# Head shares turned by transposes and summed by small products, with a new order of the work on every engine

### Which function is being tuned?

```python
# layer 0, per token: xn = layernorm(x)
f = xn @ W.T + b;  s = softmax(f f^T + distance) f
g = silu(shared(xn) + sum over the top 2 of 8 experts of score * expert(xn));  x = x + s * g
# layer 1, h = 16 heads of d = 8
w = (xn @ Wqkv.T) by heads
logits = sum(w_normed**2 over d) * temp       # w normed over the tokens
Pi = softmax(logits over the heads)
Pi_norm = Pi / (sum(Pi over the tokens) + 1e-8)
dots = einsum('bhn,bhnd->bhd', Pi_norm, w * w);  attn = 1 / (1 + dots)
out = -(w * Pi) * attn @ Wout.T + bout
g = silu(xn + 0.3 * (expert chosen by the last token)(xn) @ Wo ...);  x = x + out * g
```

### Which lines change?

`spread` no longer multiplies by 129 columns. Two transposes turn the shares, and two products with a stationary matrix of ones sum the 16 unexpanded shares of each token tile over the tokens into 16 columns, the same on every partition. VectorE multiplies these by the head mask and sums them, which leaves each partition the sum of its own head. The calls on the engines stand in a new order, with other PSUM buffers and other explicit waits.

```diff
+        SPT = sb("SPT", [128, 2, 16])
...
             def spread(b, k, free=None, n=0):
                 for i in range(2):
-                    m = e.matmul(PS[k][:, i * 129:(i + 1) * 129], PXP[c % 2][:, h, i * 128:(i + 1) * 128], C[:, 0:129], start=True, stop=True)
+                    e.matmul(PS[k][:, 256:272], ONE[:, 0:128], LG[:, c, 2 * h + i, :], start=i == 0, stop=i == 1)
+                for i in range(2):
+                    m = e.transpose(PS[k][:, i * 128:(i + 1) * 128], PXP[c % 2][:, h, i * 128:(i + 1) * 128], ident)
                 m.then_inc(p_sp, 1)
...
-                return PS[k][:, 0:258].rearrange("p (i n) -> p i n", i=2)
+                return PS[k][:, 0:256].rearrange("p (i n) -> p i n", i=2)
...
-                e.tensor_reduce(SPI[:, b:b + 1], pi(k)[:, :, 128], AX, ALU.add).then_inc(s_vec, v.up())
+                e.tensor_tensor_reduce(SPT[:, b % 2, :], PS[k][:, 256:272], c_("head"), 1.0, 0.0, ALU.mult, ALU.add, SPI[:, b:b + 1]).then_inc(s_vec, v.up())
```

The orders, in some places (SyncE's queue of DMA issues, TensorE, VectorE):

```diff
             copy_w1()
+            store_b()
             ends()
...
-            store_w2(3)
             fetch(67)
             fetch(68)
             fetch(69)
             fetch(70)
+            store_w2(1)
+            store_w2(2)
+            store_w2(3)
...
             turn_in(1, 5)
-            up(0, 6)
-            up(1, 7)
-            features(2, 0)
+            gate(1, 6)
+            turn_in(2, 7)
+            turn_f(0, 0)
+            features(2, 1)
...
+            features(12, 4)
+            features(13, 0)
+            features(14, 3)
+            features(15, 2)
+            up(7, 4)
+            up(8, 5)
             best(1)
             second(1)
-            up(10, 1)
+            up(9, 3)
+            up(10, 2)
+            positions(1, 1)
             up(11, 3)
-            positions(1, 6)
+            experts()
```

More of the change, by code:

```diff
@@ new lines, in _ @@
+            gate(4, 0, s_ft, 3)
+            features(6, 1, s_sg, 3)
+            features(7, 3)
+            down(0, 2)
+            ranks(0, 4, s_xt, 5)
+            gate(5, 5, s_sg, 4)
+            features(8, 0, s_sg, 5)
+            features(9, 1, s_f, 7)
+            turn_f(3, 3)
+            gate(6, 2, s_sh, 1)
+            fuse_b(3, s_ft, 4)
+            up(2, 4, s_places, 1)
+            up(3, 0, s_f, 9)
+            turn_f(4, 1)
+            up(4, 4, s_hh, 3)
+            down(1, 0)
+            turn_in(5, 1, s_ft, 5)
@@ new lines, in _ @@
+            gate(15, 3)
+            unit_rows(2, s_sg, 14)
+            turn_f(7, 0, s_sh, 6)
+            up(14, 1, s_sg, 15)
+            down(6, 5)
+            up(15, 4)
+            down(7, 3, s_sg, 16)
+            scores(2, 2, s_experts, 1)
+            scores(3, 0, s_ft, 8)
+            turn_p(0, 1)
+            turn_p(1, 5, s_sh, 7)
+            scores(4, 4)
+            mix(0, 7, s_nm, 1)
+            turn_p(2, 6, s_nm, 2)
+            scores(5, 2, s_nm, 3)
+            mix(1, 3, s_sh, 8)
@@ new lines, in _ @@
+            turn_p(3, 1)
+            mix(2, 0, s_nm, 4)
+            turn_p(4, 4, s_nm, 5)
+            mix(3, 5)
+            turn_p(5, 6)
+            mix(4, 7, s_s, 1)
+            scores(6, 2, s_nm, 6)
+            scores(7, 3, s_s, 2)
+            mix(5, 1)
+            scores(8, 0, s_s, 3)
+            turn_p(6, 4)
+            scores(9, 5, s_s, 4)
+            turn_p(7, 6)
+            scores(10, 7, s_s, 5)
+            mix(6, 2, s_nm, 7)
+            mix(7, 3, s_nm, 8)
+            scores(11, 0, s_nm, 9)
@@ new lines, in _ @@
+            scores(12, 1, s_s, 6)
+            turn_p(8, 4)
+            scores(13, 5, s_nm, 10)
+            turn_p(9, 6)
+            mix(8, 7, s_nm, 11)
+            turn_p(10, 2, s_s, 7)
+            scores(14, 3, s_s, 8)
+            turn_p(11, 0, s_nm, 12)
+            mix(9, 4)
+            turn_p(12, 1, s_nm, 13)
+            mix(10, 6)
+            turn_x(0, 7, s_s, 9)
+            turn_p(13, 5, s_nm, 14)
+            scores(15, 2)
+            turn_x(1, 3, s_nm, 15)
+            gate_up(0, 4, s_s, 10)
@@ new lines, in _ @@
+            gate_up(1, 0, s_pt, 12)
+            gate_up(2, 1, s_pt, 13)
+            turn_x(2, 6, s_s, 11)
+            mix(11, 7)
+            mix(12, 3, s_xg, 2)
+            gate_up(3, 2, s_nm, 16)
+            down_e(0, 4)
+            down_e(1, 0)
+            gate_up(4, 1, s_hhe, 3)
+            down_e(2, 7, s_s, 12)
+            down_e(3, 5, s_pt, 14)
+            turn_x(3, 3, s_s, 13)
+            gate_up(5, 6, s_xg, 3)
+            gate_up(6, 2)
+            gate_up(7, 4, s_ys, 1)
+            down_e(4, 0, s_ys, 2)
@@ new lines, in _ @@
+            down_e(13, 7)
+            gate_up(15, 6, s_ys, 11)
+            down_e(14, 1)
+            gate_up(16, 5, s_ys, 12)
+            down_e(15, 4, s_ys, 13)
+            gate_up(17, 2)
+            turn_x(5, 3)
+            down_e(16, 7, s_ys, 14)
+            gate_up(18, 0)
+            down_e(17, 1, s_ys, 15)
+            gate_up(19, 6)
+            down_e(18, 4, s_ys, 16)
+            gate_up(20, 5)
+            down_e(19, 2)
+            turn_x(6, 3)
+            gate_up(21, 7, s_ys, 17)
@@ new lines, in _ @@
+            down_e(20, 1, s_ys, 18)
+            gate_up(22, 0)
+            down_e(21, 4, s_ys, 19)
+            gate_up(23, 6)
+            down_e(22, 2, s_ys, 20)
+            gate_up(24, 5)
+            turn_x(7, 3)
+            down_e(23, 1, s_ys, 21)
+            gate_up(25, 7)
+            down_e(24, 4, s_ys, 22)
+            gate_up(26, 0)
+            gate_up(27, 2, s_ys, 23)
+            gate_up(28, 6)
+            turn_x(8, 3)
+            down_e(25, 5)
+            down_e(26, 1, s_ys, 24)
@@ new lines, in _ @@
+            gate_up(29, 4, s_ys, 25)
+            down_e(27, 7)
+            down_e(28, 0)
+            gate_up(30, 2)
+            down_e(29, 3, s_xg, 9)
+            fuse(0, 5, s_ys, 26)
+            turn_x(9, 6)
+            down_e(30, 1, s_ys, 27)
+            gate_up(31, 7, s_ys, 28)
+            gate_up(32, 4)
+            gate_up(33, 0, s_ys, 29)
+            gate_up(34, 3, s_ys, 30)
+            down_e(31, 2)
+            down_e(32, 5, s_fz, 1)
+            turn_x(10, 1, s_ys, 31)
+            down_e(33, 6, s_xg, 10)
@@ new lines, in _ @@
+            down_e(34, 7)
+            gate_up(35, 4)
+            gate_up(36, 0)
+            gate_up(37, 2, s_ys, 32)
+            down_e(35, 3)
+            gate_up(38, 5, s_ys, 33)
+            gate_up(39, 6, s_ys, 34)
+            gate_up(40, 7, s_ys, 35)
+            down_e(36, 1)
+            turn_x(11, 4)
+            down_e(37, 0)
+            down_e(38, 3, s_ys, 36)
+            gate_up(41, 2)
+            gate_up(42, 5)
+            down_e(39, 1, s_ys, 37)
+            down_e(40, 6)
@@ new lines, in _ @@
+            turn_x(12, 4, s_xg, 12)
+            down_e(41, 0, s_ys, 38)
+            gate_up(43, 3, s_ys, 39)
+            down_e(42, 7)
+            gate_up(44, 2)
+            gate_up(45, 1, s_ys, 40)
+            down_e(43, 5)
+            gate_up(46, 6, s_ys, 41)
+            down_e(44, 0, s_ys, 42)
+            down_e(45, 4, s_xg, 13)
+            gate_up(47, 7, s_ys, 43)
+            down_e(46, 3)
+            gate_up(48, 2)
+            gate_up(49, 5, s_ys, 44)
+            turn_x(13, 1)
@@ new lines, in _ @@
+            turn_p(14, 0, s_ys, 45)
+            turn1(0, 4, s_ys, 46)
+            down_e(47, 6)
+            gate_up(50, 7)
+            gate_up(51, 3, s_ys, 47)
+            gate_up(52, 2, s_hhe, 49)
+            turn_x(14, 1)
+            down_e(48, 5, s_hhe, 50)
+            down_e(49, 4, s_xt1, 1)
+            gate_up(53, 0, s_pt, 15)
+            down_e(50, 6, s_ys, 48)
+            down_e(51, 7)
+            gate_up(54, 1, s_xg, 15)
+            gate_up(55, 5, s_ys, 49)
+            down_e(52, 3)
@@ new lines, in _ @@
+            turn_x(15, 4, s_ys, 50)
+            gate_up(56, 2)
+            turn1(1, 6, s_ys, 51)
+            down_e(53, 0)
+            down_e(54, 7, s_ys, 52)
+            gate_up(57, 3, s_ys, 53)
+            gate_up(58, 1)
+            down_e(55, 5)
+            turn1(2, 2, s_hhe, 57)
+            down_e(56, 0, s_ys, 54)
+            gate_up(59, 7, s_ys, 55)
+            down_e(57, 5, s_ys, 56)
+            down_e(58, 3)
+            choose1(0, 6)
+            fuse(1, 1)
+            down_e(59, 0, s_ys, 57)
@@ new lines, in _ @@
+            gate_up(60, 2)
+            gate_up(61, 5, s_ys, 58)
+            choose2(0, 7)
+            gate_up(62, 4)
+            turn_x(16, 3, s_ys, 59)
+            fuse(2, 6)
+            down_e(60, 0, s_ys, 60)
+            down_e(61, 7, s_neg, 1)
+            gate_up(63, 2)
+            down_e(62, 5)
+            gate_up(64, 1, s_fz, 2)
+            fuse(3, 4)
+            gate_up(65, 3)
+            proj(0, 6, s_fz, 3)
+            proj(1, 0, s_ys, 61)
+            gate_up(66, 7, s_ys, 62)
@@ new lines, in _ @@
+            gate_up(67, 5, s_ys, 63)
+            down_e(63, 2)
+            down_e(64, 1)
+            mix(13, 4, s_fz, 4)
```

(292 more changed lines are left out.)

1232 lines of the change are left out of this document (381 added, 851 removed).

### Where does the old version spend its time?

One profiled execution on the slowest core, in us unless ns is written; L12 is line 12 of the kernel. 1 busy time (PEld: TensorE's weight loads), 2 busy tenths in 40 slices (PEclk: granted clock), 3 DMA queues, 4 the chain that ended last, 5 costly groups with the idle time before them and its releaser, 6 DMA issues.

```text
span 375.8 us, 7084 instructions
## 1 busy us (share of the span) xinstructions
PE 300.9 (80%) x2038; PEld 259.0 (69%) x2038; DVE 219.1 (58%) x831; ACT 210.3 (56%) x491; POOL 145.7 (39%) x167
## 2 busy tenths in 40 slices
PE   7999647763402269999979998998989999799995
PEld 5667435442301159999978987897987987688894
DVE  4999502970130048674424433787745996768896
ACT  2885230511000076695445544586959999959992
POOL 2105774067777400005555455646554232102010
PEclk9999977995655559999989999999999999769999
DMA  7980111022122150001214434432314721323044
GB/s 232 331 313 28 52 57 36 1 78 72 50 77 65 51 143 33 2 3 51 64 47 130 117 85 111 147 119 78 106 49 99 258 71 37 103 58 88 3 139 140
DMA packets 29013, 35.00 MB, mean 93 GB/s; under 512 B 4632, under 2 KB 22178, under 8 KB 28720
## 3 DMA queue, kind: packets, MB, share of 16 engines
q1 hardware_dynamic: 24656, 26.09, 24.2%
q0 software_dynamic: 4320, 8.47, 6.7%
HBM read 21.93 MB, written 14.12 MB: 96 GB/s over the span
## 4 chain that ended last, share of the span: by engine, by line
PE 67%; another core or an unknown queue 18%; DVE 6%; issue 4%; ACT 3%; DVEq 0%; POOL 0%; ACTq 0%; POOLq 0%
PE PS L575 15%; PE PS L583 9%; PE PS L667 5%; PE PS L654 4%; PE PS L546 4%; PE PS L526 3%; PE PS L510 2%; PE PS L633 2%; PE PS L478 2%; PE PS L504 2%; PE PS L536 2%; PE PS L561 2%; PE PS L610 2%; PE PS L518 2%
## 5 line engine op out<-in xcount | busy, mean ns | idle before, releaser
L2402 POOL DMA_INDIRECT yc_scratch<-YS,XS x71 | 72.2, 1016 | 116.0 <-ACT YS L1954 99.6
L575 PE MATMUL PS<-XG,XT 128*128 128x128 f32 x568 | 70.3, 276 | 0.0
L575 PEld LDWEIGHTS PS<-XG,XT 128*128 128x128 f32 x568 | 66.6, 192 | 0.4 <-issue 0.2
L1315 DVE COPY XT<-WE 128x512 f32 x71 | 30.9, 443 | 53.7 <-PE PS L575 47.5
L583 PE MATMUL PS<-WE,HHE 128*128 x284 | 44.3, 287 | 10.4 <-DVE HHE L1303 7.0
L2386 POOL DMA_INDIRECT xs_scratch<-XA,POS x32 | 32.3, 1010 | 40.4 <-issue 40.4
L583 PEld LDWEIGHTS PS<-WE,HHE 128*128 128x128 f32 x284 | 37.2, 194 | 15.2 <-issue 14.5
L1947 ACT ACTIVATE EP<-PS 128x256 f32<-128x256 f32 x71 | 26.0, 385 | 32.3 <-PE PS L575 25.6
L2386 POOL DMA_INDIRECT xs_scratch<-XB,POS x32 | 31.2, 976 | 9.8 <-issue 9.8
L526 PE MATMUL PS<-FT 128*128 128x256 f32 x64 | 19.0, 433 | 19.3 <-issue 19.3
L1954 ACT ACTIVATE YS<-PS,XS 128x128 f32<-128x128 f32 x71 | 25.3, 372 | 10.7 <-PE PS L583 9.3
(11 more groups left out here) (219 smaller groups left out, 640.8 us busy)
## 6 DMA issues: line engine op xcount, KB each, us to landing
XS<-xs_scratch SPq DMA_DIRECT2D x71, 65.0 KB
XB<-yc_scratch SPq DMA_DIRECT2D x8, 512.0 KB, 4.6
WE<-in_we SPq DMA_DIRECT2D x1, 3072.0 KB, 14.2
X<-in_x SPq DMA_DIRECT2D x8, 256.0 KB, 5.0
out<-X SPq DMA_DIRECT2D x8, 256.0 KB, 2.2
S<-wf_scratch SPq DMA_DIRECT2D x7, 257.0 KB
XB<-wf_scratch SPq DMA_DIRECT2D x6, 257.0 KB
yc_scratch<-YS,XS POOLq DMA_INDIRECT x71
```

The lines of the kernel that those rows point to most:

```text
L575: m = e.matmul(PS[k][:, f * 128:(f + 1) * 128], WC[:, u % 4, f * 128:(f + 1) * 128], XG[:, g % 2, j * 128:(j + 1) * 128], start=True, stop ...
L1315: e.tensor_copy(WC[:, u % 4, :], WE[:, bass.ds(reg[u // 4][u % 4], 512)]).then_inc(s_wc, 1)
L2402: e.indirect_dma_start(out=yc, out_offset=bass.IndirectOffsetOnAxis(ap=XS[:, g % 4, j, 128:129].bitcast(U32), axis=0), in_=YS[:, u % 8, :] ...
```

### How fast was the old version?

| what | before |
|---|---|
| time, median of 3 (lowest to highest) | 377.88 us (377.15 to 384.0) |
| profiled execution: time, span | 378.04 us, 375.8 us |
| PE busy | 300.9 us (80%) |
| DVE, ACT, POOL busy | 219.1, 210.3, 145.7 us |
| chain that ended last: PE | 67% of the span |
| chain: another core or an unknown queue | 18% |
| PE, granted clock 103 to 140 us | 9.35 us busy of 37, 0.50 |

### Did it help?

The edit cost 4.4% of the run time.

The changed kernel takes 396.16 us (median of 10 runs, 390.85 to 397.27) against 377.71 us before (10 runs, 376.63 to 384.0): ratio 1.044, 95% interval 1.039 to 1.049. It is slower by about 18 us, outside the range of 363 to 389.

The account below looks back on a forecast made before the run. GpSimd's scatters were taken to bound the kernel up to about 135 us and TensorE from 140 us. From 377.9 us, plus 2 for the spread, minus 4 for the order, it forecast about 376 us, range 363 to 389.

Parts of the forecast that it names:

- Two limits in turn, GpSimd's scatters and then TensorE: Whole kernel: GpSimd's row scatters set the pace to about 135 us, TensorE from 140 us, busy about 219 of 236 us.
- the pauses around 100 to 140 us: Behind the scatter stretch: engines pause with nothing to wait for that the profile names; TensorE starts again at 135 us.
- The second scatter stays at 76 us: Before the second routing: work counts on TensorE, VectorE and ScalarE hardly change, so the second scatter series still starts at 76 us.
- The new order wins back about 4 of TensorE's 17 idle us after 140 us: After 140 us: moving transposes of F, late mixes and loads forward saves an estimated 4 us of TensorE's idle time.
- The spread costs 0.12 us a batch, 2 us in all: Spread on TensorE: a new batch takes 0.67 us against 0.55, adding 2 us over 16 batches.
- The strongest way to the other side: Ahead of the second routing: nameless pauses delay the second scatter some 11 us, giving 387 us; slower overall had chance 0.23.

### Why was the prediction wrong?

The prediction was 376 us with 363 to 389 as its range; the kernel takes 396.16 us against 377.71 before (ratio 1.044). The main cause is the new order of the work: it was to win back 4 us of TensorE's idle time, and instead the expert work starts later. Three traces with the new order up to the first three expert units have the first unit's first products done at 174.7 us on average, four with the old order at 168.1, and no trace of one kind reaches into the other. In the first pair of traces, the changed kernel and the kernel before, TensorE's last product comes 19.0 us later: 5.8 us are lost up to the last of the 64 scatters, 3.7 from there to the first expert unit, 6.1 in the stretch of the 71 units, and 3.4 in the last part, from the last unit on.

Part of this first difference is chance. The kernel before took 377.7 us on that chip and 387.6 and 385.4 on two others, the changed one 396.2 and 397.7. By the means of the traces the stretch up to the first expert unit costs 6.6 us, the units 3.6, less surely, and the last part 5.5, together 15.7, against 18.5 and 12.2 by the medians on two chips. Of the 15.7 the order accounts for 9.0 (6.6 + 3.6, less 1.2 that its last part is shorter with the old spread), the new spread for 6.7, of which about 3 are its own work and the rest time at 1.2 GHz. The times alone do not settle the shares: with the order alone the kernel lost 2.4% (1.3 to 3.5), with the spread alone 1.6% (0.2 to 2.9). Nor do the parts simply add up: with the old order put back up to the first three units of the changed kernel the first unit came 4.3 us earlier than in the first trace of the changed kernel, but the units took 4.2 us longer, and the kernel took 396.38 us.

- **Two limits in turn, GpSimd's scatters and then TensorE.** Right in outline. But the pauses around 100 to 140 us, put down as waits for nothing named, were the signals of TensorE reaching other engines late while GpSimd scatters: a product on record as ended at 38.3 us was signalled at 62.34, another that ended at 91.64 us was copied at 138.59. With the scatters held until all positions existed, the first of these copies ran at 38.30 us and the second positions came at 56.1 us instead of 81.5.
- **The second scatter stays at 76 us, since the counts of work ahead of it hardly change.** This step failed first in time. It came at 82.34 us, and the last scatter ended at 133.2 us, not 127.4. What counted was not how much work stands ahead of the second routing but which results it waits for while signals are late: in the new order ScalarE, in strict order, stood from 37.0 to 62.37 us before one copy, and TensorE behind it from 47.1 to 63.11, with the features of four batches that the routing needs still to come. But only a part of the 5.9 us is the order's. In the kernel before the late signals ahead of the routing were 1 to 12 us late in its first trace; in three other traces with the old order ScalarE too stood for 12 to 17 us before one copy, and the second series started at 79.88, 81.43 and 81.44 us, against 81.83 to 83.16 with the new order. So the 76 us of the recorded trace were the earliest of four, a piece of luck, and the last scatter is 2.7 us later by the means.
- **The new order wins back about 4 of TensorE's 17 idle us after 140 us.** Failed, with the wrong sign. From the last scatter to the first expert unit's first products pass 37.3 to 37.8 us with the old order and 41.0 to 41.7 with the new, because TensorE has more to do there: 33.7 to 35.1 us instead of 29.5 to 31.3. In the first pair of traces TensorE did 68.6 us of work before 140 us instead of 82.1 (elsewhere 70.3 to 71.2 instead of 74.9 to 77.1), and what it had not done was pushed behind. After the first expert unit it idled about 17.4 us, where it had 12.7, and its time at 1.2 GHz after 165 us grew from 13.7 to 27.3 us. The transposes that moved forward were held by the same late signals: TensorE did 0.57 us of work from 103 to 140 us, where it had done 9.35.
- **The spread costs 0.12 us a batch, 2 us in all.** Nearly right for its own work: rows at full clock give 0.62 us against 0.45, not 0.67 against 0.55, so 2.8 us over 16 batches, and the last part of the kernel with the spread alone is 2.9 us longer. What was not in the sum is the clock. With the new order and the old spread the last part has 6.8 us at 1.2 GHz, with the new spread 13.7, and there the spread costs 6 to 7 us. Whether the spread makes that stretch longer is not shown, since it also varies from 3.4 to 10.2 us with the old spread.
- **The strongest way to the other side: the pauses fall ahead of the second routing, and it starts 11 us later, 387 us.** The right kind, and too small in reach: the start was 5.9 us later, but it was neither the whole of the loss ahead of the expert work nor the only loss, and the time went 9 us beyond that figure.

Not settled: by which path the scatters delay TensorE's signals, and whether by their issue or by their transfers; why the clock came back after 6.8 us in one kernel and 13.7 in the other; how much of the 3.6 us in the units belongs to the order, since the ranges touch and most of it goes with the time at 1.2 GHz; and whether a better order ahead of the expert work would shorten the changed kernel at all.

### What carries over to other kernels?

Before an order is changed, list what each in-order engine waits for while a long series of indirect DMAs is being issued: a copy of a TensorE result placed there can stand tens of microseconds (25.4 here) and hold everything behind it. What gains by this is not shown here: with the scatters held until all positions existed the kernel took 404.6 us. Then count what an order places between the end of that series and the first work that depends on it: one more call each of the shared expert, of the attention and of the transposes of fetched rows went with 4 us here. Price a replacement product at both clock levels of the place where it will run, from start to start of several neighbouring rows. And where the time before varies between chips (377.7 to 387.6 us here), a row of one trace, such as the start of a series, is a sample and not a constant.

### What was not expected of the hardware?

- While GpSimd issued scatters one every 1.28 us, signals from TensorE to ScalarE and VectorE came late: by up to 12 us in the first series of the kernel before, by up to 24 us in that of the changed one, and by 47 and 51 us for one copy each in later ones (the changed kernel, and that with the scatters held); between the series by 0.01 to 0.02 us. They did not come late at once: in the kernel before the series starts at 30.5 us, and a product that ended at 39.29 us was signalled at 39.31. Where a stall ended, the signals came 0.04 to 0.06 us apart. Signals to TensorE stayed prompt (0.11 us). In the changed kernel the stall ended about 5 us after the last scatter (133.2 to 138.59 us), whose last packet is on record as done at 134.2.
- Products of 16 columns are dear for their size: two of them, four records, take 0.36 us at full clock (378.50 to 378.86), two transposes 0.26 us (378.86 to 379.12), though a transpose moves eight times as many columns as such a product.
